# Two attention layers on one core: the preparation of the weights reordered, and next-stage weights loaded ahead of two barriers

## The chip, the core and the metric

The kernel runs on one core of a Trainium2 chip, as one program. The metric is the device time of one execution in microseconds (us), the median of some runs. TensorE (PE in the profile) multiplies matrices, VectorE (DVE), ScalarE (ACT) and GpSimd (POOL) work on elements, and SyncE (SP) issues the DMA transfers. PEld is TensorE's loading of weights, which runs beside its matmuls; SPq is SP's queue.

## The reference

The input `x` has 8 batches of 512 channels and 32 x 32 = 1024 positions. Two layers follow one another, all in float32:

```python
# layer 0: 8 heads of 64 channels
n = group_norm(x)                                  # 32 groups
q, k, v = split(qkv_w @ n)                         # per head
x1 = x + out_w @ (softmax(q.T k / sqrt(512)) v) + out_b
# layer 1: one head of 512 channels
h = group_norm(x1)
q, k, v = wq @ h + bq, wk @ h + bk, wv @ h + bv
out = x1 + wp @ (softmax(q.T k / sqrt(512)) v) + bp
```

## The kernel before

The program has three stages, each a block of five instruction streams (one for each engine) with a barrier of all engines behind it. The order of the instructions is written out by hand, and engines wait for one another by semaphores. SP issues every DMA, in the order in which it is written, and a wait of SP holds back all that stands behind it.

To keep the precision of float32, an operand is split in two parts of type float32r: `hi` is the rounded value (ScalarE) and `lo` the difference (VectorE). A product of two split operands is three matmuls (`three`, L421 to L423).

**Stage 1, `split_weights`.** Sixteen chunks of weights of layer 0 (128 x 512 each, in 4 groups) are loaded into `raw`, split into `both` (`hi(g)`, `lo(g)`), and stored to `w_split_dram` (2 MB a group). For layer 1 the weights are multiplied with one another beforehand: M_V is `wv` times `wp`, M_G is `wq` times `wk`, whose rows TensorE first brings into order by transpositions (L295). Both products are float32 matmuls into `prod`, a tile of four PSUM banks (L275 and L302); ScalarE copies them to `pairs`, and SP stores them to `w_pairs_dram`. `bias_columns` (L282) makes three columns of biases. Besides, the first batch of `x` is normalised: statistics on VectorE, two tiny matmuls (L360, L376), then `n_hi` (ScalarE), `tile_mid` (VectorE, L405) and `n_lo` (GpSimd, L416). SP waits for all its stores before the barrier.

**Stage 2, `attend_heads`.** For each of 8 batches the four pairs of heads take 8 steps of 128 queries each, 32 steps, in a pipeline of 34. At its head, for batch 0 alone, SP loads `w_qk` (L586) and `w_vo` (L590) from `w_split_dram`; TensorE projects four quarters of the keys and four of the queries (`project`); each is split and copied by four DMAs to `k_both` or `q_both` (`copy_item`, L600 and L602). Then come `scores(0, 0)` and `scores(0, 1)` (L737), then the value products `project_v(0)` to `project_v(7)` with further scores in between. At the end of a batch `project_out` makes four outputs, VectorE adds the residual (L1000), and SP stores `x1` (L631). After the last batch SP waits for the stores of `x1` before the barrier.

**Stage 3, `attend_single`.** For each of 8 batches TensorE makes queries with M_G (`project_q`), values with M_V (`project_v`), scores, transpositions and sums. Before the first batch, SP loads the eight chunks of M_G and M_V (L1208), ScalarE and VectorE split them into `w_g` and `w_m` (L1378, L1453), and VectorE adds up the keys' bias in eight passes over 1024 columns (`dot_part`, `key_bias_dot`, L1468 and L1471) before `q_lo` (L1457). The second value product waits for both.

## Time and profile before

| | |
|---|---|
| median of 3 runs | 3496.41 us (3494.99 to 3497.30) |
| profiled execution | 3500.24 us, of which its span, first to last instruction, is 3498.4 us |
| mean granted clock of TensorE | 0.991 of full speed |
| instructions | 58907 |

Times in the rows are us from the start of the span. In a timeline row stand the start, the length, the engine, the line, the operation, out<-in, the form, and in brackets the idle time of the engine just before it and what ended it. Digits are left out of tile names: `x` can be `x1` in DRAM, `w_v` is `w_v1`, and `pt_hi` at the head of stage 2 holds the first keys and queries.

### The profile page before, as it was taken

What the parts mean: (1) busy time and instruction counts of PE and PEld (TensorE: products, weight loads), DVE (VectorE), ACT (ScalarE), POOL (GpSimd) and SP (SyncE); (2) the same over time, 40 slices, a digit from 0 to 9 for tenths busy, and PEclk for the clock granted to TensorE, in tenths of its full rate; (3) what the DMA queues carried; (4) which work ended last, traced back from release to release, by engine and by line L of the source; (5) the groups of instructions that cost most, each with busy time, mean ns of one, the idle gap of its engine ahead of it and who ended that gap; (6) DMA issues with size and microseconds to landing.
All of it is one profiled execution on the core that took longest, in us unless ns stands there. A gap on an engine that the chain in (4) does not pass through costs nothing. (4 is left out here: it accounts for less than half of the span.)

```text
span 3498.4 us, 58907 instructions
## 1 busy us (share of the span) xinstructions
PE 3382.5 (97%) x22656; PEld 3057.7 (87%) x22656; DVE 2067.4 (59%) x3491; ACT 1851.3 (53%) x3543; POOL 1077.9 (31%) x976
## 2 busy tenths in 40 slices
PE   6999999999999999999999999989999999999999
PEld 4898898898899899889889889869898999989998
DVE  2587487487488578568658748753434434344332
ACT  2588488488478578658748848832222222222221
POOL 1245145145234434424524514511120211202110
PEclk8999999999999999999999999999999999999999
DMA  6432532533434433343343253231112211122101
GB/s 262 127 95 70 158 99 77 157 84 96 133 91 103 130 93 99 93 131 98 80 150 91 75 158 90 72 108 44 67 43 67 73 49 61 43 67 73 49 25 37
DMA packets 197718, 324.88 MB, mean 93 GB/s; under 512 B 22976, under 2 KB 154176, under 8 KB 195648
## 3 DMA queue, kind: packets, MB, share of 16 engines
q1 hardware_dynamic: 197440, 321.11, 31.2%
q8 instruction: 182, 2.98, 0.4%
q14 instruction: 96, 0.79, 0.1%
HBM read 176.31 MB, written 44.04 MB: 63 GB/s over the span
## 5 line engine op out<-in xcount | busy, mean ns | idle before, releaser
L1071 POOL TENSOR_SCALAR probs<-probs,inverse 128x1024 f32<-128x1024 f32 x512 | 575.5, 1126 | 1127.1 <-DVE inverse L990 1127.0
L994 DVE TENSOR_TENSOR pt_lo<-turn,pt_hi 128x512 fp32r<-128x512 f32 x1024 | 700.3, 685 | 88.2 <-ACT pt_hi L886 65.3
L886 ACT ACTIVATE pt_hi<-turn 128x512 fp32r<-128x512 f32 x1024 | 611.3, 597 | 141.2 <-PE turn L753 120.9
L878 ACT ACTIVATE probs<-slot,neg_max 128x1024 f32<-128x1024 f32 x512 | 569.8, 1113 | 205.2 <-DVE neg_max L984 205.2
L753 PE MATMUL turn<-tables,probs 128*128 128x128 f32 x4096 | 619.4, 274 | 45.6 <-DVE pt_lo L994 40.0
L984 DVE TENSOR_REDUCE neg_max<-slot 128x1 f32<-128x1024 f32 x512 | 619.4, 1211 | 9.3 <-PE slot L737 7.6
L753 PEld LDWEIGHTS turn<-tables,probs 128*128 128x128 f32 x4096 | 487.0, 141 | 131.1 <-POOL probs L1071 43.2
L737 PE MATMUL slot<-k_both,q_both 128*128 128x512 f32 x2048 | 560.8, 396 | 8.8 <-DMA q_both<-pt_hi 7.5
L769 PE MATMUL mix<-pt_hi,vt 128*128 128x256 f32 x2048 | 494.7, 323 | 3.5 <-DVE pt_lo L994 2.4
L769 PE MATMUL mix<-pt_lo,vt 128*128 128x256 f32 x2048 | 410.8, 282 | 0.0
L737 PEld LDWEIGHTS slot<-k_both,q_both 128*128 128x128 f32 x2048 | 353.8, 190 | 58.9 <-DMA q_both<-pt_hi 7.7
L1597 POOL TENSOR_SCALAR probs<-probs,inverse 128x1024 f32<-128x1024 f32 x64 | 71.8, 1123 | 933.9 <-DVE inverse L1516 933.9
L769 PEld LDWEIGHTS mix<-pt_hi,vt 128*128 128x128 f32 x2048 | 309.8, 191 | 6.8 <-DVE pt_lo L994 4.1
L769 PEld LDWEIGHTS mix<-pt_lo,vt 128*128 128x128 f32 x2048 | 315.6, 189 | 0.0
L421 PE MATMUL mix<-n_hi,w_qk 128*128 128x256 f32 x1024 | 291.4, 285 | 12.3 <-POOL n_lo L416 7.3
L421 PE MATMUL mix<-pt_hi,v_hi 128*128 128x256 f32 x1024 | 292.4, 286 | 1.4 <-DVE pt_lo L1520 1.4
L423 PE MATMUL mix<-n_hi,w_qk 128*128 128x256 f32 x1024 | 290.5, 284 | 0.0
L422 PE MATMUL mix<-pt_lo,v_hi 128*128 128x256 f32 x1024 | 290.5, 284 | 0.0
L423 PE MATMUL mix<-pt_hi,v_lo 128*128 128x256 f32 x1024 | 290.5, 284 | 0.0
L422 PE MATMUL mix<-n_lo,w_qk 128*128 128x256 f32 x1024 | 290.0, 283 | 0.0
L1410 ACT ACTIVATE pt_hi<-turn 128x512 fp32r<-128x512 f32 x128 | 76.5, 598 | 357.1 <-PE turn L1318 357.1
L990 DVE RECIPROCAL inverse<-total 128x1 f32<-128x1 f32 x512 | 83.8, 164 | 232.7 <-ACT probs L878 230.8
(144 smaller groups left out, 6411.9 us busy)
## 6 DMA issues: line engine op xcount, KB each, us to landing
q_both<-stage SPq DMA_DIRECT2D x496, 128.0 KB, 2.4
x_in<-x SPq DMA_DIRECT2D x120, 512.0 KB, 4.1
w_qk<-w_split_dram SPq DMA_DIRECT2D x64, 512.0 KB, 3.9
w_vo<-w_split_dram SPq DMA_DIRECT2D x64, 512.0 KB, 4.9
k_both<-stage SPq DMA_DIRECT2D x496, 64.0 KB, 2.0
probs<-x SPq DMA_DIRECT2D x32, 512.0 KB, 5.2
x<-probs SPq DMA_DIRECT2D x32, 512.0 KB, 5.5
y<-x SPq DMA_DIRECT2D x32, 512.0 KB, 4.1
```

The lines of the kernel that those rows point to most:

```text
L421: nc.tensor.matmul(out, w_hi, m_hi, start=first, stop=False)
L422: nc.tensor.matmul(out, w_hi, m_lo, start=False, stop=False)
L423: return nc.tensor.matmul(out, w_lo, m_hi, start=False, stop=last)
L737: mm = nc.tensor.matmul(slot[:, at, cols], q_both[:, e, part, qs], k_both[:, g % 2, e, cols], start=(part == 0), stop=(part == 1))
L753: mm = nc.tensor.transpose(turn[:, a % 2, jj, t * P:(t + 1) * P], probs[:, tile_of(2 * (c // 2) + t, c % 2), j * P:(j + 1) * P], ident)
L769: mm = nc.tensor.matmul(mix[:, c % 2, 0:QU], vt[:, 2 * a + jj, h, :], part[:, a, jj, :], start=(k == 0 and a + jj == 0), stop=(k == 1 and ...
L878: nc.scalar.activation(probs[:, k, :], slot[:, r.slot(("S", i, e)), :], ACT.Exp, bias=neg_max[:, k:k + 1], accum_out=total[:, k:k + 1]).th ...
L886: nc.scalar.activation(pt_hi[:, a], turn[:, a % 2], ACT.Copy).then_inc(turn_hi, 1)
L984: nc.vector.tensor_reduce(neg_max[:, k:k + 1], slot[:, r.slot(("S", i, e)), :], AX_X, ALU.max, negate=True).then_inc(max_ready, 1)
L990: nc.vector.reciprocal(inverse[:, k:k + 1], total[:, k:k + 1]).then_inc(inverse_ready, 1)
L994: nc.vector.tensor_tensor(pt_lo[:, a], turn[:, a % 2], f(pt_hi[:, a]), ALU.subtract).then_inc(turn_lo, 1)
L1071: nc.gpsimd.tensor_scalar(probs[:, k, :], probs[:, k, :], inverse[:, k:k + 1], 1.0, ALU.mult, ALU.mult).then_inc(probs_ready, 1)
```

## The change

In stage 1 the eight pieces of `wv` and `wp` (128 x 512) are loaded first, each pair with a semaphore of its own, and TensorE begins product V with the first pair: the loop over the contraction (`mt`) is now the outer one. `raw` has four buffers, one for each group. The transpositions go in four halves, two of them through a PSUM tile of their own (`flip`), and VectorE copies the second matrix's rows. The products are split into `hi` and `lo` right out of PSUM, into buffers that live through all stages (`w_a`, `w_b`, `w_c`), and stored so; stage 3 splits nothing. `tile_mid` of the first batch goes from VectorE to GpSimd. The first `w_qk` is loaded in stage 1, into `w_b`, and SP no longer waits for its stores before the barrier, but at the head of stage 2. There, in batch 0, `project_v(0)` and `project_v(1)` come ahead of the first scores. `w_a` is `w_vo` in stage 2 and M_V in stage 3, `w_b` is `w_qk` and then half of M_G, `w_c` is one of the two halves of `k_both` and then the other half of M_G; in the last batch SP loads them behind their last reader, and it no longer waits for the stores of `x1` before the barrier, but behind it.

```diff
@@ split_weights
-        raw = sb("w_raw", [P, 2, 4, HALF])
+        raw = sb("w_raw", [P, GROUPS_OF_4, 4, HALF])
...
+        flip = ctx.enter_context(nc.psum_tensor("w_flip", [P, 2, HALF], F32))
...
+            for mt in range(KT):
+                sp.dma_start(wv[:, mt], w_in[:, W_V1 + mt, :]).then_inc(pair_in[mt], 16)
+                sp.dma_start(wp[:, mt], w_in[:, W_P1 + mt, :]).then_inc(pair_in[mt], 16)
             for i in range(KT):
                 sp.dma_start(first_x[:, i], x[0, i * P:(i + 1) * P, :]).then_inc(x_loaded[i], 16)
...
+            store(0)
+            store_product(0, M_V, 0, m_stored)
+            store_product(1, M_V, 1, m_stored)
+            store(1)
+            sp.wait_ge(m_stored, 32)
+            sp.wait_ge(w_stored[0], 16)
+            load_qk(0, W_QK + 1)
+            load_qk(1, W_QK)
+            store(2)
+            store(3)
+            store_product(2, M_G, 0, g_stored)
+            store_product(3, M_G, 1, g_stored)
...
             hi(0)
+            product_hi(M_V, 0)
+            product_hi(M_V, 1)
+            q_rows(0)
+            q_rows(1)
             hi(1)
             for ct in range(KT):
                 norm.tile_hi(act, 0, ct, first_x[:, ct], n_hi[:, ct])
...
+            hi(2)
+            hi(3)
+            product_hi(M_G, 0)
+            product_hi(M_G, 1)
...
+            lo(0)
             dve.wait_ge(group_full, 2)
...
+            product_lo(0, M_V, 0)
+            product_lo(1, M_V, 1)
             norm.coefficients(dve, 0, 0)
-            for ct in range(KT):
-                norm.tile_mid(dve, 0, ct, first_x[:, ct])
-            for g in range(2, GROUPS_OF_4):
+            k_rows(0)
+            k_rows(1)
+            for g in range(1, GROUPS_OF_4):
                 lo(g)
...
+            for mt in range(KT):
+                pe.wait_ge(pair_in[mt], 32)
+                for ct in range(KT):
+                    last = product(ct, wv, wp, [mt])
+            last.then_inc(prod_done, 1)
...
+            flips(wq, 0, flip)
+            bias_columns(0, wp, V_BV)
+            norm.var_matmul(pe, 0, group[:, 1]).then_inc(group_full, 1)
+            pe.wait_ge(prod_lo, 1)
+            flips(wq, 1, prod[:, 0:2])
+            pe.wait_ge(q_rows_copied, 1)
+            flips(wk, 0, flip)
+            pe.wait_ge(prod_lo, 2)
+            flips(wk, 1, prod[:, 2:4])
+            pe.wait_ge(q_rows_copied, 2)
+            pe.wait_ge(k_rows_copied, 2)
...
-                norm.tile_lo(pool, 0, ct, first_x[:, ct], n_hi[:, ct], n_lo[:, ct])
+                norm.tile_mid_and_lo(pool, 0, ct, first_x[:, ct], n_hi[:, ct], n_lo[:, ct])
@@ attend_heads
-            load_qk(K_SLOT, W_QK + 1)
-            load_qk(Q_SLOT, W_QK)
+            sp.wait_ge(g_stored, 32)
+            for k in range(2):
+                sp.wait_ge(w_stored[k], 16 * (CHUNKS // 8))
             for c in range(4):
                 load_vo(c, W_V, v_loaded)
...
+                if last:
+                    sp.wait_ge(slot_full, r.full(b, ("S", 3 * JT - 1, 1)))
+                    sp.dma_start(f(w_bc[1][:]), pairs_dram[:, M_G, 2:4]).then_inc(g_loaded, 16)
+                    sp.wait_ge(proj_full, b * ITEMS + ITEMS)
+                    sp.dma_start(f(w_bc[0][:]), pairs_dram[:, M_G, 0:2]).then_inc(g_loaded, 16)
                 for m in range(KT):
                     residual(m)
...
                 for m in range(KT):
-                    if not last:
-                        sp.wait_ge(slot_full, r.full(b, ("OUT", m)))
+                    sp.wait_ge(slot_full, r.full(b, ("OUT", m)))
+                    if last:
+                        sp.dma_start(f(w_vo[:, m]), pairs_dram[:, M_V, m]).then_inc(m_loaded[m], 16)
+                    else:
                         load_vo(m, W_V, v_loaded)
...
-            for m in range(KT):
-                sp.wait_ge(y_stored[m], 16 * B)
...
+                if b == 0:
+                    project_v(0)
+                    project_v(1)
                 scores(0, 0)
                 scores(0, 1)
-                project_v(0)
-                project_v(1)
+                if b > 0:
+                    project_v(0)
+                    project_v(1)
@@ attend_single
-            for i, (w, which, kt) in enumerate(chunks):
-                sp.dma_start(staged(i), pairs_dram[:, which, kt]).then_inc(w_loaded[i], 16)
+            for m in range(KT):
+                sp.wait_ge(x1_stored[m], 16 * B)
...
             pe.wait_ge(norm.lo_done, B * KT + KT)
-            pe.wait_ge(w_lo, KT)
+            pe.wait_ge(g_loaded, 32)
             project_q(U, 0, 0).then_inc(slot_full, 1)
-            pe.wait_ge(w_lo, 2 * KT)
+            for kt in range(KT):
+                pe.wait_ge(m_loaded[kt], 16)
...
-            for i in range(2 * KT):
-                split_lo(i)
             dve.wait_ge(norm.lo_done, B * KT + KT)
```

Three places in the order of instructions, before and after. The first is all of stage 1 on TensorE, before (one row is a group of like instructions; `w_prod` is the products' tile, `first_group` the norm's):

```order
L360 MATMUL first_group<-norm_mean_var,tables 128x4
L376 MATMUL first_group<-norm_var,tables 128x4
L275 MATMUL w_prod<-w_p,w_v 128x512 x16
L282 MATMUL w_bias<-vecs,w_p 128x1 x16
L295 MATMUL w_prod<-tables,w_q 128x128 x16
L295 MATMUL w_prod<-tables,w_k 128x128 x16
L302 MATMUL w_prod<-w_k_rows,w_q_rows 128x512 x16
L282 MATMUL w_bias<-vecs,w_k_rows 128x1 x16
L282 MATMUL w_bias<-vecs,w_q_rows 128x1 x16
```

And with the change:

```order
L312 MATMUL w_prod<-w_p,w_v 128x512 x16
L409 MATMUL first_group<-norm_mean_var,tables 128x4
L320 MATMUL w_flip<-tables,w_q 128x128 x8
L327 MATMUL w_bias<-vecs,w_p 128x1 x16
L425 MATMUL first_group<-norm_var,tables 128x4
L320 MATMUL w_prod<-tables,w_q 128x128 x8
L320 MATMUL w_flip<-tables,w_k 128x128 x8
L320 MATMUL w_prod<-tables,w_k 128x128 x8
L312 MATMUL w_prod<-w_k_rows,w_q_rows 128x512 x16
L327 MATMUL w_bias<-vecs,w_k_rows 128x1 x16
L327 MATMUL w_bias<-vecs,w_q_rows 128x1 x16
```

Product V has moved ahead of the norm's two matmuls, the transpositions are in four halves, and one half goes ahead of the first bias columns.

The second place is SP's end of stage 1 and head of stage 2, before (the branches are the barrier; `w_split_dram` and `w_pairs_dram` hold the split chunks and the products):

```order
L180 DMA w_split_dram<-w_split 128x4096 x2
L198 DMA w_pairs_dram<-w_pairs 128x2048 x2
L127 UNCONDITIONAL_BRANCH
L576 UNCONDITIONAL_BRANCH
L586 DMA w_qk<-w_split_dram 128x1024 x2
L590 DMA w_vo<-w_split_dram 128x1024 x4
```

And with the change, where `w_a` is `w_vo`, `w_b` is `w_qk` and `w_c` the first half of `k_both`:

```order
L191 DMA w_pairs_dram<-w_b 128x2048
L191 DMA w_pairs_dram<-w_c 128x2048
L187 DMA w_split_dram<-w_split 128x4096
L194 DMA w_b<-w_split_dram 128x1024 x2
L187 DMA w_split_dram<-w_split 128x4096 x2
L191 DMA w_pairs_dram<-w_a 128x2048 x2
L128 UNCONDITIONAL_BRANCH
L623 UNCONDITIONAL_BRANCH
L637 DMA w_a<-w_split_dram 128x1024 x4
L647 DMA w_c<-pt_hi 64x256 x16
```

The loads of `w_qk` have moved ahead of the barrier and of the stores of two groups, and the products' stores are four.

The third place is VectorE's head of stage 3, before:

```order
L1453 TENSOR_TENSOR w_g<-probs,w_g 128x512 x4
L1453 TENSOR_TENSOR w_m<-probs,w_m 128x512 x4
L1468 TENSOR_SCALAR key_bias_dot<-n_hi,turned_vecs 128x1024
L1471 SCALAR_TENSOR_TENSOR key_bias_dot<-n_hi,turned_vecs,key_bias_dot 128x1024 x3
L1471 SCALAR_TENSOR_TENSOR key_bias_dot<-n_lo,turned_vecs,key_bias_dot 128x1024 x4
L1457 SCALAR_TENSOR_TENSOR q_lo<-slot,turned_vecs,q_hi 128x256 x4
```

And with the change:

```order
L1512 TENSOR_SCALAR key_bias_dot<-n_hi,turned_vecs 128x1024
L1515 SCALAR_TENSOR_TENSOR key_bias_dot<-n_hi,turned_vecs,key_bias_dot 128x1024 x3
L1515 SCALAR_TENSOR_TENSOR key_bias_dot<-n_lo,turned_vecs,key_bias_dot 128x1024 x4
L1501 SCALAR_TENSOR_TENSOR q_lo<-slot,turned_vecs,q_hi 128x256 x4
L1529 TENSOR_TENSOR v_lo<-slot,v_hi 128x1024
L1536 COPY key_bias<-mix 128x8
```

The eight splits of the products are gone from there, and the passes for the keys' bias come first.

## Rows read from the trace of the kernel before

**Rows 1.** The page's first part: busy time, share of the span, instructions.

```profile
PE 3382.5 (97%) x22656; PEld 3057.7 (87%) x22656; DVE 2067.4 (59%) x3491; ACT 1851.3 (53%) x3543; POOL 1077.9 (31%) x976
```

**Rows 2.** The timeline from 0 to 100 us, all engines.

```profile
5.55 2.19 ACT L213 ACTIVATE w_split<-w_raw 128x512 fp32r<-128x512 f32 x4 [3.55 <-DMA w_raw<-w_in]
...
6.35 0.44 SPq L191 DMA_DIRECT2D w_k<-w_in  x1
...
17.88 0.59 PE L376 MATMUL first_group<-norm_var,tables 128*128 128x4 f32 x2 [0.85 <-DVE norm_var L372]
...
18.64 16.55 PE L275 MATMUL w_prod<-w_p,w_v 128*128 128x512 f32 x32 [0.17 <-DMA w_p<-w_in]
...
35.03 4.61 PE L282 MATMUL w_bias<-vecs,w_p 128*128 128x1 f32 x32
...
42.50 3.65 PE L295 MATMUL w_prod<-tables,w_q 128*128 128x128 f32 x16 [2.86 <-ACT w_pairs L223]
...
51.56 1.88 ACT L226 ACTIVATE w_k_rows<-w_prod 128x2048 f32<-128x2048 f32 x1 [3.50 <-PE w_prod L295]
...
53.49 15.70 PE L302 MATMUL w_prod<-w_k_rows,w_q_rows 128*128 128x512 f32 x32 [1.97 <-ACT w_k_rows L226]
...
80.44 0.16 DVE L262 COPY turned_vecs<-w_bias 128x8 f32<-128x8 f32 x1
...
81.10 0.79 SPq L586 DMA_DIRECT2D w_qk<-w_split_dram  x2
...
85.26 0.58 PE L421 MATMUL mix<-n_hi,w_qk 128*128 128x256 f32 x1 [4.94 <-DMA w_qk<-w_split_dram]
```

**Rows 3.** DMA issues from 0 to 100 us: count, size each, median us to landing.

```profile
w_split_dram<-w_split SPq DMA_DIRECT2D x4, 2048.0 KB, 11.0
...
w_k<-w_in SPq DMA_DIRECT2D x1, 1024.0 KB, 17.4
```

**Rows 4.** Stretches: PE, PEld, DVE, ACT, POOL busy, then PEclk, DMA share, GB/s.

```profile
54.40:58.20 3.80, 3.80 (x6) 1.54 (x5) 0.00 (x0) 0.00 (x0) 0.00 (x0) 0.55 0.00 0
...
2318.50:2330.80 12.30, 0.00 (x0) 0.02 (x1) 4.11 (x6) 3.23 (x6) 0.00 (x0) 0.60 0.64 200
```

**Rows 5.** The timelines of SP, TensorE and ScalarE at the head of stage 2.

```profile
89.10 10.13 SPq L600 DMA_DIRECT2D k_both<-pt_hi  x16
...
106.02 3.52 PE L737 MATMUL slot<-k_both,q_both 128*128 128x512 f32 x8 [7.50 <-DMA q_both<-pt_hi]
...
112.32 0.60 ACT L868 ACTIVATE vt<-turn 128x512 fp32r<-128x512 f32 x1 [0.28 <-PE turn L423]
...
115.04 0.60 ACT L868 ACTIVATE vt<-turn 128x512 fp32r<-128x512 f32 x1 [2.12 <-PE turn L423]
```

**Rows 6.** The timelines of VectorE, TensorE and ScalarE around the second barrier.

```profile
2318.49 1.28 DVE L1000 SCALAR_TENSOR_TENSOR probs<-slot,vecs,probs 128x1024 f32<-128x1024 f32 x1 [4.16 <-PE slot L423]
...
2330.81 0.55 PE L421 MATMUL slot<-n_hi,w_g 128*128 128x256 f32 x1 [12.36 <-DVE w_g L1453]
...
2333.59 0.81 DVE L1468 TENSOR_SCALAR key_bias_dot<-n_hi,turned_vecs 128x1024 f32<-128x1024 f32 x1
...
2338.51 1.57 ACT L1382 ACTIVATE q_hi<-slot,turned_vecs 128x256 fp32r<-128x256 f32 x4 [5.56 <-PE slot L423]
...
2343.56 1.65 DVE L1457 SCALAR_TENSOR_TENSOR q_lo<-slot,turned_vecs,q_hi 128x256 fp32r<-128x256 f32 x4
...
2345.32 0.47 PE L421 MATMUL slot<-w_m,n_hi 128*128 128x512 f32 x1 [1.38 <-DVE q_lo L1457]
```

**Rows 7.** The timeline again: VectorE's subtractions of 2048 elements in stage 1.

```profile
33.11 3.77 DVE L235 TENSOR_TENSOR w_split<-w_raw,w_split 128x2048 fp32r<-128x2048 f32 x1 [2.91 <-ACT w_split L210]
...
40.62 2.29 DVE L235 TENSOR_TENSOR w_split<-w_raw,w_split 128x2048 fp32r<-128x2048 f32 x1 [3.74 <-ACT w_split L210]
```

**Rows 8.** The page's costliest groups: busy, mean ns, idle before.

```profile
L421 PE MATMUL mix<-n_hi,w_qk 128*128 128x256 f32 x1024 | 291.4, 285 | 12.3 <-POOL n_lo L416 7.3
...
L421 PE MATMUL mix<-pt_hi,v_hi 128*128 128x256 f32 x1024 | 292.4, 286 | 1.4 <-DVE pt_lo L1520 1.4
```

More of the change, by code:

```diff
@@ L1191, in x_count @@
             return b * (8 * 2 * KT) + 16 * (k // 2 + 1)
-        chunks = [(w, which, kt) for w, which in ((w_g, M_G), (w_m, M_V)) for kt in range(KT)]
-        def staged(i):
-            return probs[:, i // 2, (i % 2) * HALF:(i % 2 + 1) * HALF]
         block = ctx.enter_context(nc.Block())
@@ L1256, in project_q @@
                         rows = slice(m * P, (m + 1) * P)
[L1257 removed]
+                        mm = three(nc, slot[:, at, m * QU:(m + 1) * QU], w_g[kt][:, 0, rows], w_g[kt][:, 1, rows],
                                    n_his[par][:, kt, cols], n_los[par][:, kt, cols], kt == 0, kt == KT - 1)
```

217 lines of the change are left out of this document (109 added, 108 removed).

## The prediction

> **What bounds the kernel now.** The page's first part comes first: TensorE is busy for 97% of the span [rows 1]. A change that takes no matmul away can only win where TensorE stands idle, so the next view is the list of what TensorE waited for, stretch by stretch, and then the timeline of those stretches. Three places stand out, and the change touches all three. In stage 1 TensorE does two weight products and some transpositions, with gaps, and starts its first product only at 18.64 us; stage 2's first matmul comes at 85.26, after 4.94 us of waiting for its weights [rows 2]. At the head of stage 2 TensorE waits 7.50 us for the first query copy, until 106.02 [rows 5]. Between stages 2 and 3 it is idle for 12.36 us until 2330.81, and its second value product starts only at 2345.32, behind VectorE's `q_lo` [rows 6]. From there on TensorE is the chain to the end, so an earlier start is worth its full length. The sum is three differences of start times.
>
> **Stage 1: product V first.** The first 1 MB load was issued at 0.72 and ScalarE went on with it at 5.55; `wk`, 8 MB into the queue, landed at 6.35 + 17.4 = 23.75 [rows 2, 3]. So 7 MB took 18.2 us, 2.6 us per MB. The first piece of `wv` and `wp` is 0.5 MB at the head of the queue: 5.55 − 1.3 = 4.25 us. A further piece lands each 1.3 us and TensorE needs some 4 us for one, so only the first is waited for. The product took 35.03 − 18.64 = 16.4 us, its slow head included [rows 2]: done at 20.7. The mean matmul (0.6, as the variance one at 17.88) ends at 21.3, and its statistics are ready by then: 4 MB are in by 13.4, and VectorE no longer has `lo(0)` ahead of them. `wk` now has 7 MB to its end, so it lands at 23.75 − 2.6 = 21.15, just in time.
>
> Then, on TensorE: 8 transpositions (3.65/16 = 0.23 each: 1.8) to 23.1; the first 16 bias columns (4.6) to 27.7; the variance matmul to 28.3 [rows 2]. Now it waits for VectorE: reading the variance (0.3 with the handovers) and `product_lo` of the first half, for which the nearest row is VectorE's 128x1024 pass out of PSUM, 1.28 [rows 6]: 29.9. The other 24 transpositions (5.5) end at 35.4. The last copy of `wk_rows` has half the 2048 elements that took ScalarE 1.88 [rows 2], so 0.94, or 1.28 by the VectorE row; I take 1.28: 36.7. From product G to stage 2's first DMA it was 81.10 − 53.49 = 27.6 us [rows 2], and nothing in it changes: 64.3. There `w_qk` is already in SBUF, so TensorE starts at about 64.4, where it started at 85.26. **Term 1: 20.9 us.** Bounds: the start waits for a whole MB (5.55, −1.3) and product G runs as long as product V (−0.9), so 18.7 below; above, transpositions at the higher clock (half of 5.5, +2.7) and no slow head in G (the stretch 54.40 to 58.20 stood at 0.55 of the clock, that is 1.2 GHz of 2.4 nearly throughout [rows 4], so half of 3.8, +1.9): 25.5.
>
> What I cost at nothing: the four `tile_mid` that move from VectorE to GpSimd, the split of the products (ScalarE and VectorE, instead of the copies), the 2 MB more of stores. Cover: product G and the bias columns, up to 64. Their end is the store queue: 10 MB of loads, 12 MB of stores and 1 MB of `w_qk` at 2.6 us per MB, from 2.95 on, are through at 62.8. SP waits for these stores at the head of stage 2, ahead of the `w_vo` loads and of the `k_both` copies. Before, the first copy was issued at 89.10, 3.8 us after TensorE's start [rows 5], so now it is due at 68.2; four `w_vo` loads take 1.6 (0.79 for two [rows 2]); the stores may land until 66.6. Past that, each us is lost.
>
> **The rule that speaks against this part** is what VectorE and GpSimd do to each other. VectorE's 128x2048 subtraction took 3.77 us while GpSimd was at work and 2.29 alone [rows 7]. Three such subtractions now meet GpSimd's longer list, 1.5 us more each, 4.5 in all: about 67.3 instead of 62.8 for the stores, some 0.7 past the limit. I take 0, since the first two store and the queue can be filled in between; the upper bound is 4.6, if the landing also takes the median 11.0 us of the big stores [rows 3] after product G's second half is split at about 55.7, 66.7 plus 4.5. The Trainium skill (SBUF — State Buffer, "Who interferes with whom") says that a VectorE instruction with two SBUF inputs and a GpSimd instruction that reads SBUF exclude each other for the whole instruction. The 3.77 agrees with a block, and by the rule the sum would be 41.2 less 0.7 to 4.6; without it, 41.2.
>
> **The head of stage 2.** From TensorE's start to the first scores it was 106.02 − 85.26 = 20.8 us, of which the last 7.50 was waiting: SP issues 16 key copies in 10.13 us and then the queries' [rows 5], and that pace stays. Now `project_v(0)` and `project_v(1)` run inside the wait. One takes 115.04 − 112.32 = 2.72 us [rows 5], two 5.4, which fit. The 8 score matmuls took 3.5 us after the long wait [rows 5]; at the pace of `project_v`, 12 matmuls of the same width in 2.72, they take 1.8. With 2.1 us of waiting left instead of 7.5 I take the fast pace: 1.6 more. **Term 2: 7.0 us**, 5.4 at the old pace.
>
> **The barrier into stage 3.** VectorE's last residual ends at 2318.49 + 1.28 = 2319.8 [rows 6]. It no longer waits for SP's stores and eight loads, nor for eight splits. Over the first barrier, VectorE's last instruction ended at 80.60 and SP was at work at 81.10 [rows 2], so 0.5 us: VectorE starts `key_bias_dot` at 2320.3 instead of 2333.59, and TensorE `project_q`. From the first dot to the end of `q_lo` it is 2345.21 − 2333.59 = 11.6 us [rows 6]: 2331.9. TensorE for its part has 48 matmuls of 256 columns and `project_v(0)` with 24 of 512, each 5.4 by the pace above: 2331.2, so VectorE decides by a little and TensorE goes on at 2332.0 where it did at 2345.32. **Term 3: 13.3 us.** If the clock stays low over the idle stretch, `project_q` takes 7.7 (2330.81 to 2338.51 [rows 6]) and TensorE is through at 2333.5: 11.8. The last `w_vo` load, now issued at 2318.5 ahead of the last two stores, has 7 us until it is needed. SP's `x_in` and `y` loads start where they did, well ahead of their readers.
>
> **Sum:** 20.9 + 7.0 + 13.3 = 41.2 us. The profiled execution took 3500.2 (span 3498.4) and would take 3459.0; it stood 3.8 above the median of the runs, so I expect 3496.4 − 41.2 = **3455.2 us**.
>
> **Rivals.** *Half clock at both restarts:* for it speaks that product G, after a wait of only 2 us for the rows, had the stretch at 0.55 [rows 4]; against it, that TensorE is busy longer before either wait here. It costs 1.6 and 1.5: 3458.3. The Trainium skill (TensorE: Matmul & The Clock Gate, "HAM oscillation") tells of runs of matmuls that each begin slowly because of waits for data between them. The mean of 0.60 over 2318.50 to 2330.80 [rows 4] agrees for a long wait; no run here shows a wait of 2 us after a long busy stretch.
>
> *Late stores:* the 4.6 us above, at SP's wait at the head of stage 2: 3459.8.
>
> *The barrier itself is slow:* TensorE and VectorE always had a DMA to wait for there, which would hide a slow start. TensorE's first matmul came 4.2 us after SP's first DMA [rows 2]. If both barriers need that, 8.4 are lost: 3463.6. SP's 0.5 us over the same barrier speaks against it. In this case the loads ahead of the barriers bring little of what they are for.
>
> *Faster clock in stage 1:* the 4.6 us of term 1's upper bound: 3450.6.
>
> *Slower:* weights, keys and the stage 3 tiles lie elsewhere in SBUF. If that made each of the 8 x 34 steps of stage 2 longer, it decides from (41.2 + 7)/272 = 0.18 us per step; 0.2 would give 3509.6. Against it: matmuls of one form take 285 and 286 ns on quite different tiles [rows 8].
>
> **How the numbers follow.** Chances: the forecast 0.50, half clock 0.18, late stores 0.13, faster clock 0.10, slow barrier 0.07, slower tiles 0.02. From 3449.5 to 3462 leaves out the last two. A difference of 0.2%, 7 us, is about what a measurement of this kernel can tell from none; all cases but the last are far faster, and I leave 0.01 for no change.
>
> **What would show it.** Product V starts near 4.3 and G near 36.7; TensorE's first `mix` matmul comes near 64.4 without a wait for `w_qk`; SP's first `w_vo` load directly behind the barrier, not later than 66.6; two value products ahead of the scores and about 2 us of waiting between; `key_bias_dot` 0.5 us after the last residual, and no wait for `w_g`. Wrong it would be if TensorE waits for `product_lo` or `wk_rows` much longer than 1.3 us, if SP is late with the copies, or if the steps of stages 2 and 3 have changed their length.

## The result and the profile after

The changed kernel took 3465.07 us (median of 4, 3459.1 to 3467.89), the kernel before 3496.86 beside it: a ratio of 0.9905 [0.9891, 0.9919], 31.8 us less. The forecast was 3455.2 with a range to 3462: right in direction, 9.9 us too low. The profiled execution took 3465.01 us, of which 3463.1 are its span, 35.3 below the span of before. The profiled execution of before stood 3.8 us above its median; an experiment below shows where.

TensorE does the same matmuls in a shorter span; this line of the page's first part answers to [rows 1].

```profile
PE 3382.0 (98%) x22656; PEld 3059.2 (88%) x22656; DVE 2067.4 (60%) x3485; ACT 1845.7 (53%) x3537; POOL 1087.8 (31%) x980
```

The timelines of TensorE and SP in stage 1 and into stage 2 answer to [rows 2]. Product V starts at 4.17, G at 36.74, stage 2's first matmul at 63.02.

```profile
4.17 16.14 PE L312 MATMUL w_prod<-w_p,w_v 128*128 128x512 f32 x32 [4.17 <-DMA w_p<-w_in]
...
22.42 1.09 PE L320 MATMUL w_flip<-tables,w_q 128*128 128x128 f32 x8 [1.99 <-DMA w_k<-w_in]
...
36.74 13.97 PE L312 MATMUL w_prod<-w_k_rows,w_q_rows 128*128 128x512 f32 x32 [1.41 <-DVE w_k_rows L278]
...
57.78 1.45 SPq L191 DMA_DIRECT2D w_pairs_dram<-w_a  x2
...
63.02 0.55 PE L470 MATMUL mix<-n_hi,w_b 128*128 128x256 f32 x1 [0.95 <-PEq L128]
...
69.25 1.75 SPq L637 DMA_DIRECT2D w_a<-w_split_dram  x4
...
71.04 10.35 SPq L647 DMA_DIRECT2D w_c<-pt_hi  x16
```

Product G is 13.97 us long, where it took 15.70. SP, however, begins its `w_vo` loads (into `w_a`) only at 69.25, 6.2 us after TensorE's start: until then it waits for the stores of M_G, issued at 57.78. The DMA issues from 0 to 100 us (count, size each, median us to landing) answer to [rows 3].

```profile
w_pairs_dram<-w_a SPq DMA_DIRECT2D x2, 1024.0 KB, 8.9
...
w_k<-w_in SPq DMA_DIRECT2D x1, 1024.0 KB, 13.5
...
w_c<-pt_hi SPq DMA_DIRECT2D x16, 64.0 KB, 3.8
```

Why the stores of M_G are late stands in the timelines of VectorE and GpSimd, which answer to [rows 7].

```profile
36.51 5.49 DVE L266 TENSOR_TENSOR w_split<-w_raw,w_split 128x512 fp32r<-128x512 f32 x4
...
41.93 3.12 DVE L262 TENSOR_TENSOR w_split<-w_raw,w_split 128x2048 fp32r<-128x2048 f32 x1
...
36.30 1.19 POOL L459 TENSOR_SCALAR first_x<-first_x,norm_a,norm_b 128x1024 f32<-128x1024 f32 x1 [6.35 <-ACT n_hi L448]
...
42.99 4.26 POOL L465 TENSOR_TENSOR n_lo<-first_x,n_hi 128x1024 fp32r<-128x1024 f32 x1
...
48.52 2.36 POOL L465 TENSOR_TENSOR n_lo<-first_x,n_hi 128x1024 fp32r<-128x1024 f32 x1
...
54.12 2.30 DVE L296 TENSOR_TENSOR w_pair_bias<-vecs 128x4 f32<-128x4 f32 x1
```

GpSimd begins its first `tile_mid` 0.2 us ahead of VectorE's `lo(1)`, and the two then take turns: `lo(1)` takes 5.49, an `n_lo` of GpSimd 4.26 or 2.36, and an operation on 4 elements 2.30. `store(1)` follows `lo(1)`, ScalarE's `hi(3)` waits for that store, VectorE's `lo(3)` follows `hi(3)`, and product G is split behind `lo(3)` and the operation on 4 elements.

The timelines of ScalarE and TensorE at the head of stage 2 answer to [rows 5].

```profile
79.07 0.38 ACT L912 ACTIVATE pt_hi<-mix 128x256 fp32r<-128x256 f32 x1 [8.09 <-DMA w_c<-pt_hi]
...
79.96 0.58 PE L470 MATMUL mix<-n_hi,w_b 128*128 128x256 f32 x1 [6.54 <-DVE pt_hi L1027]
...
87.48 0.60 ACT L925 ACTIVATE vt<-turn 128x512 fp32r<-128x512 f32 x1 [2.36 <-PE turn L472]
...
90.00 1.98 PE L790 MATMUL slot<-w_c,q_both 128*128 128x512 f32 x8
...
90.20 0.60 ACT L925 ACTIVATE vt<-turn 128x512 fp32r<-128x512 f32 x1 [2.12 <-PE turn L472]
```

The wait has moved: TensorE no longer waits for the queries' copy ahead of the scores, but 6.54 us within the projections, since ScalarE's fifth item (which reuses the first one's buffer) waits 8.09 for the first key's copies. Scores come 27.0 us behind TensorE's start, where they came 20.8 behind it. Behind the 6.54 us TensorE's clock stands at half (third figure from the end):

```profile
80.00:82.00 2.00, 2.00 (x9) 2.00 (x10) 0.43 (x1) 0.33 (x1) 0.00 (x0) 0.50 0.41 98
```

The timelines around the second barrier answer to [rows 6], the stretches behind (the clock is the third figure from the end) to [rows 4].

```profile
2296.01 1.28 DVE L1061 SCALAR_TENSOR_TENSOR probs<-slot,vecs,probs 128x1024 f32<-128x1024 f32 x1 [4.16 <-PE slot L472]
...
2298.09 0.81 DVE L1512 TENSOR_SCALAR key_bias_dot<-n_hi,turned_vecs 128x1024 f32<-128x1024 f32 x1 [0.79 <-PEq L478]
...
2298.32 0.35 PE L470 MATMUL slot<-n_hi,w_b 128*128 128x256 f32 x1 [2.35 <-PEq L478]
...
2308.07 1.65 DVE L1501 SCALAR_TENSOR_TENSOR q_lo<-slot,turned_vecs,q_hi 128x256 fp32r<-128x256 f32 x4
...
2318.40 1.03 ACT L1445 ACTIVATE v_hi<-slot 128x1024 fp32r<-128x1024 f32 x1 [6.08 <-PE slot L472]
```

```profile
38.00:44.00 6.00, 6.00 (x15) 2.66 (x14) 6.00 (x5) 3.40 (x3) 5.92 (x3) 1.00 0.34 141
...
2299.00:2302.00 3.00, 3.00 (x16) 3.00 (x15) 2.93 (x3) 0.00 (x0) 0.00 (x0) 0.50 0.99 407
```

VectorE goes on 0.8 us after its last residual, TensorE after 2.35 us of idling. Its clock, still full at 2298.3, stands at 0.50 from 2299 to 2302.

### The profile page after: what moved, and what is told of

It reads as the page before. It is cut to its first block and busy times, and to the rows that moved or that the text cites. A ratio compares the mean times of both kernels' runs of the same rounds, so it can differ in the third digit from the quotient of the medians.

```text
span 3463.1 us, 58902 instructions
## 1 busy us (share of the span) xinstructions
PE 3382.0 (98%) x22656; PEld 3059.2 (88%) x22656; DVE 2067.4 (60%) x3485; ACT 1845.7 (53%) x3537; POOL 1087.8 (31%) x980
## 5 line engine op out<-in xcount | busy, mean ns | idle before, releaser
L470 PE MATMUL mix<-n_hi,w_b 128*128 128x256 f32 x1024 | 292.0, 285 | 12.7 <-DVE pt_hi L1027 6.5
L472 PE MATMUL mix<-n_hi,w_b 128*128 128x256 f32 x1024 | 291.1, 284 | 0.0
L471 PE MATMUL mix<-n_lo,w_b 128*128 128x256 f32 x1024 | 290.7, 284 | 0.0
L790 PE MATMUL slot<-k_both,q_both 128*128 128x512 f32 x1024 | 282.5, 398 | 0.0
L790 PE MATMUL slot<-w_c,q_both 128*128 128x512 f32 x1024 | 279.4, 396 | 1.3
```

What stands on the lines that cost most here:

```text
L470: nc.tensor.matmul(out, w_hi, m_hi, start=first, stop=False)
L471: nc.tensor.matmul(out, w_hi, m_lo, start=False, stop=False)
L472: return nc.tensor.matmul(out, w_lo, m_hi, start=False, stop=last)
L790: mm = nc.tensor.matmul(slot[:, at, cols], q_both[:, e, part, qs], k_both[g % 2][:, e, cols], start=(part == 0), stop=(part == 1))
```

## The experiments

Each kernel was timed beside the kernel before on the same chip, so the table gives medians as us below that. The other columns are of the one profiled execution: when GpSimd's first `tile_mid` began after VectorE's `lo(1)`, how long `lo(1)` took, TensorE's first matmul of stage 2 (T0), the first scores behind T0, and the time from the last residual to the second `v_hi` of stage 3.

| kernel | below before | GpSimd after lo(1) | lo(1) | T0 | scores | residual to v_hi |
|---|---|---|---|---|---|---|
| before (three executions) | | | | 84.8 to 85.3 | 20.5 to 20.8 | 34.2 to 35.1 |
| changed | 31.8 | -0.21 | 5.49 | 63.0 | 27.0 | 22.4 |
| changed, once more | 31.6 | -0.22 | 5.49 | 66.4 | 27.4 | 22.3 |
| GpSimd later | 37.4 | 2.60 | 2.49 | 62.1 | 25.3 | 22.2 |
| keys first | 34.8 | 0.31 | 3.33 | 63.9 | 25.3 | 22.3 |
| old order | 29.6 | 0.01 | 3.33 | 60.0 | 25.1 | 22.3 |
| GpSimd later, old order | 31.3 | 2.60 | 2.49 | 58.8 | 24.5 | 22.3 |
| stores before the barrier | 31.1 | 0.68 | 2.49 | 62.4 | 22.1 | 27.8 |
| filled gap | 34.5 | -0.03 | 5.49 | 61.1 | 30.6 | 21.2 |
| GpSimd later, keys first | 38.7 | 2.60 | 2.49 | 63.8 | 23.6 | 21.2 |
| these two, filled gap | 37.3 | 2.59 | 2.49 | 61.5 | 24.6 | 21.2 |
| GpSimd later, tiny loads | 38.2 | 2.60 | 2.49 | 63.2 | 21.0 | 21.2 |
| GpSimd later, spread loads | 33.6 | 2.60 | 2.49 | 64.0 | 25.7 | 21.2 |
| GpSimd later, ScalarE's queue | 34.7 | 2.60 | 2.49 | 58.8 | 26.6 | 22.3 |
| GpSimd later, two and two | 37.5 | 2.60 | 2.49 | 60.4 | 25.1 | 22.3 |
| the same, filled gap | 39.9 | 2.59 | 2.49 | 62.3 | 22.3 | 21.2 |

In a row of one execution an earlier T0 is partly lost again, as the stores and copies behind it don't come earlier with it; the medians carry 4 or 5 executions and are uncertain by about 4.5 us (the intervals of the ratios reach some 0.0013 to either side), the difference of two of them by about 6.

**GpSimd later.** The theory is that the late stores come from GpSimd's and VectorE's taking turns.

```diff
             norm.power(pool, group_read, 2)
+            pool.wait_ge(lo_done, 2)
             for ct in range(KT):
                 norm.tile_mid_and_lo(pool, 0, ct, first_x[:, ct], n_hi[:, ct], n_lo[:, ct])
```

> The changed kernel, but GpSimd's four pairs (tile_mid, n_lo) of the first batch wait until VectorE has done lo(1). Theory A (VectorE and GpSimd exclude each other in stage 1: lo(1) took 5.49 us instead of 2.49, so store(1), hi(3), lo(3) and the product's stores come late, and SP waits for them at the head of stage 2 ahead of the key copies): lo(1) back to 2.5 us, the last product store landed by about 64 instead of 69.2, first key copy 3.9 us after TensorE's first projection instead of 8.0, first scores 21 to 22 us after it instead of 27.0; about 6 us less than the changed kernel, some 3459 us. Rival B (the store queue is simply full: 12 MB of stores and 1 MB of w_qk need until 69 whatever the engines do): landing at 68 to 69 as now, no gain, 3465.

It took 3458.67 us, 0.9891 [0.9878, 0.9905] of before. The timelines of VectorE, SP, ScalarE and TensorE:

```profile
36.92 2.49 DVE L266 TENSOR_TENSOR w_split<-w_raw,w_split 128x512 fp32r<-128x512 f32 x4
...
65.14 1.75 SPq L638 DMA_DIRECT2D w_a<-w_split_dram  x4
...
75.59 0.39 ACT L913 ACTIVATE pt_hi<-mix 128x256 fp32r<-128x256 f32 x1 [5.81 <-DMA w_c<-pt_hi]
...
76.49 0.58 PE L471 MATMUL mix<-n_hi,w_b 128*128 128x256 f32 x1 [4.25 <-DVE pt_hi L1028]
```

The `w_vo` loads come 28.0 us behind product G's start instead of 32.5: for the stores the theory stands. The scores, due at 21 to 22 us, came at 25.3: ScalarE still waits 5.81 us for the first key's copies, and TensorE (the last row) 4.25, with its clock at 0.50 from 76 to 82 us. The median gains 5.6 (37.4 less 31.8), which the uncertainty covers; between the two profiled executions the scores come 2.6 us earlier (90.0 and 87.4).

**Keys first.** SP issues the copies of the first two keys ahead of the wait for the stores.

```diff
-            sp.wait_ge(g_stored, 32)
...
-            for c in range(4):
-                load_vo(c, W_V, v_loaded)
             for n in PER_PAIR:
+                if n == K + 2:
+                    sp.wait_ge(g_stored, 32)
...
+                    for c in range(4):
+                        load_vo(c, W_V, v_loaded)
                 copy_item(None, 0, n)
```

> The changed kernel, but SP issues the first two key quarters' copies ahead of its wait for the stores and of the w_vo loads. Theory A (the wait holds back the copies, and the w_vo loads issued right ahead of them delay their landing): first key copy 3.9 us after TensorE's first projection though the stores land at 69 as before; the fifth projection's split is not held by the first copy's landing; first scores about 23.5 us after the first projection instead of 27.0; 3.5 us less than the changed kernel, 3461.5 us. Rival (the head of stage 2 is bound by SP's pace of issuing or by the w_vo landing, not by the wait): scores at 27 as now, 3465.

It took 3461.3 us, 0.9901 [0.9888, 0.9915], near the expected time, but 3.0 us against the changed kernel lie within the uncertainty, and the trace has the gain only in part: the first six items were free, the seventh and eighth then waited for copies behind the loads, until 84.0 and 85.0, and TensorE waited 2.5 us for `w_vo` in the value products. The scores came 25.3 us behind T0, not 23.5. The run below with both edits shows this apart from GpSimd.

**Old order.** In the first batch the scores stand ahead of the value products again, with and without the later GpSimd.

```diff
-                if b == 0:
-                    project_v(0)
-                    project_v(1)
                 scores(0, 0)
                 scores(0, 1)
-                if b > 0:
-                    project_v(0)
-                    project_v(1)
+                project_v(0)
+                project_v(1)
...
```

(The values' `hi` and `lo` on ScalarE and VectorE go back in the same way.)

> The changed kernel, but in batch 0 the first two value products stand behind the first scores again, as before the change. With the copies late as they are, the first query copy lands at about 87 to 88 and the scores would start there instead of at 90.0, but 5.4 us of value products come after them: 2.7 to 4.5 us more than the changed kernel, 3468 to 3469.5. Rival (the order is worth its forecast whatever the copies do): 7.0 more, 3472. Rival (the order is worth nothing, as TensorE is held elsewhere): 3465.

> GpSimd waits for lo(1) as in pool_later, and the old order of scores and value products as in old_order. With the stores in time this prices the order as the prediction did: TensorE waits some 7.5 us for the first query copy and has the scores at 1.2 GHz, 7.0 us more than pool_later, so 3466 if that comes to 3459. Rival: if the copies stay late, the difference to pool_later is that of old_order to the changed kernel, 2.7 to 4.5 us.

They took 3466.49 us, 0.9917 [0.9903, 0.993], and 3464.84, 0.9908 [0.9895, 0.9922]. With the stores in time the order is worth 6.2 us (37.4 less 31.3; the four times of either kernel do not overlap), near the 7.0 of term 2; with the late stores about 2 (31.8 less 29.6), which the medians can't tell from nothing. By the traces, ScalarE's first `pt_hi` of the steps comes 7.3 us later behind T0 in the old order with the stores in time (53.2 and 45.9) and 5.3 with the late ones (52.9 and 47.6); T0 itself was some 3 us earlier in both executions of the old order, and from the start of the span the differences are 4.0 and 2.3. So the order does what it was credited with where SP is in time; how much is left of it with the late stores stays open.

**Stores before the barrier.** SP waits for the stores of `x1` ahead of the second barrier again.

```diff
+            for m in range(KT):
+                sp.wait_ge(y_stored[m], 16 * B)
```

> SP waits for the stores of x1 ahead of the barrier into stage 3 again, as in the kernel before; all else as changed. Theory: TensorE and VectorE go on when the barrier lets them, so the wait that was taken out is worth what it lasted. In the changed kernel SP's first x_in load, which stands behind that wait, comes at 2303.02, and VectorE's key_bias_dot at 2298.09: 4.9 us later, 3470.0, with the first matmul of stage 3 at about 2303.2 instead of 2298.32. Rival: TensorE is held by something else there (the clock and VectorE's eight dots take as long whenever they start, but some of it is made up while the loads land earlier for them); then less than 2 us, at most 3467.

It took 3467.02 us, 0.9916 [0.9903, 0.993]. The median is only 0.7 us worse against before than the changed kernel's; taken alone it would fit the rival as well, and the uncertainty covers both. The profiled execution (3463.67) had the luck of a free `lo(1)`, so its stretches have to be read apart. VectorE, GpSimd, SP and TensorE:

```profile
37.13 2.49 DVE L266 TENSOR_TENSOR w_split<-w_raw,w_split 128x512 fp32r<-128x512 f32 x4
...
37.81 2.71 POOL L459 TENSOR_SCALAR first_x<-first_x,norm_a,norm_b 128x1024 f32<-128x1024 f32 x1 [6.34 <-ACT n_hi L448]
...
65.44 1.75 SPq L637 DMA_DIRECT2D w_a<-w_split_dram  x4
...
76.12 0.39 PE L470 MATMUL mix<-n_hi,w_b 128*128 128x256 f32 x1 [2.17 <-DVE pt_hi L1029]
...
2296.16 0.81 DVE L1514 TENSOR_SCALAR key_bias_dot<-n_hi,turned_vecs 128x1024 f32<-128x1024 f32 x1 [5.84 <-PEq L478]
```

At the barrier VectorE now waits 5.84 instead of 0.79, and from the last residual to the second `v_hi` it takes 27.8 instead of 22.4: the wait was worth 5.4 us by the trace, as the theory has it. And in stage 1 GpSimd came 0.7 us behind `lo(1)`: this time it was GpSimd's operation that took 2.71 instead of 1.19, the `w_vo` loads came at 65.44, and the scores 22.1 us behind T0, with 2.17 us of waiting on TensorE and its clock at 1.00 behind (76 to 82 us), although the same loads stood ahead of the copies. In the changed kernel as it stands, a few tenths of a us decide who waits.

**Filled gap.** Twelve matmuls that nobody reads stand in TensorE's gap ahead of stage 3.

```diff
                 if not last:
                     project(b, STEPS + LAG + 2, PAIRS, LATE)
+                else:
+                    pe.wait_ge(mix_read, b * STEPS + STEPS)
+                    for i in range(12):
+                        nc.tensor.matmul(mix[:, 0, 0:QU], o_hi[:, 0, 0:P], o_hi[:, 0, 0:QU], start=True, stop=True)
```

> The changed kernel, with 12 matmuls of 256 columns that nobody reads, on TensorE behind the last output of stage 2, so that the 2.35 us in which TensorE stands idle ahead of stage 3 become about 1 us. Theory: the clock went to half from 2298.9 to 2302 because TensorE stood idle; with the gap filled it stays at full speed, the queries take 5.8 instead of 7.5 us, VectorE's q_lo decides, and 1.5 us come back: 3463.5. Rival: the clock falls without regard to so short a gap, and the windows behind 2298.9 stand at 0.5 again: 3465.0, or a little more if the dummy matmuls hold up the barrier.

It took 3463.56 us, 0.9903 [0.989, 0.9917]. TensorE's first matmul of stage 3, and the stretch behind it:

```profile
2298.66 0.36 PE L470 MATMUL slot<-n_hi,w_b 128*128 128x256 f32 x1 [0.92 <-PEq L478]
```

```profile
2299.00:2303.00 4.00, 4.00 (x36) 4.00 (x35) 3.89 (x4) 0.00 (x0) 0.00 (x0) 1.00 0.80 324
```

The clock stays at 2.4 GHz and the stretch to the second `v_hi` is 1.1 us shorter than the changed kernel's. The median can't show that much.

**GpSimd later and keys first; the same with the gap filled.**

> Both edits together: GpSimd begins its tile_mid behind VectorE's second lo, and SP issues the copies of the first two keys ahead of its wait for the stores and of the w_vo loads. Theory: with the stores in time, what is left of the loss at the head of stage 2 is that the first key copies land behind 2 MB of w_vo loads (5.8 us of waiting on ScalarE for them in the run with the later GpSimd). Without it the first scores come about 21 us behind TensorE's start, with the two value products inside the wait, 4 us earlier than with the later GpSimd alone: 3454.5, and no wait of ScalarE for w_c at the first copies. Rival: the key copies share the queues with the w_vo loads in any order, and what the first two gain the next two lose (they were held at 84 us in the run with the keys first): 3458 to 3459, as with the later GpSimd alone.

> GpSimd later, first keys ahead of the w_vo loads, and the 12 matmuls that fill the gap ahead of stage 3. If the three losses are separate (late stores, key copies behind the w_vo loads, half clock at the second restart) the gains add: 6.4 + 4 + 1.5 off the changed kernel's 3465.0, so 3453. If only the later GpSimd counts, 3458.7.

They took 3459.4 us, 0.9891 [0.9878, 0.9905], and 3460.83, 0.9895 [0.9882, 0.9909]. By the trace the rival of the first holds in the main: its sixth item was free, its seventh waited 8.21 us for copies that stood behind the loads, and TensorE waited 2.3 us for `w_vo`; of the 4 us expected, the scores show 1.7 (25.3 and 23.6). The medians (38.7 and 37.4) can't decide it. The second gained nothing: its scores took 3.48 us at about half the clock (0.58 from 86 to 88 us) instead of 2.08, and ahead of stage 3 the first's clock had not fallen either. The first's TensorE there and the stretch behind,

```profile
2293.70 0.36 PE L471 MATMUL slot<-n_hi,w_b 128*128 128x256 f32 x1 [2.26 <-PEq L479]
```

```profile
2294.00:2298.00 4.00, 4.00 (x36) 4.00 (x35) 3.89 (x4) 0.00 (x0) 0.00 (x0) 1.00 0.83 336
```

After 2.3 us of idling, then, the clock falls in some executions and not in others. The table's last column tells: 22.2 to 22.4 where it fell, 21.2 where it did not. Leaving aside the kernel with the stores ahead of the barrier, it fell in 8 of the 11 profiled executions with the gap as it is, and in none of the 3 with the gap filled; that the filler holds it up is likely, on few executions.

**The changed kernel once more**, unchanged.

> The changed kernel itself once more, beside the next three. Its four times went from 3459.1 to 3467.9, over 8 us, where the two kernels with the later GpSimd stayed within 3.3. Theory: whether GpSimd's tile_mid falls on VectorE's lo(1) is decided anew in each execution (in the run with the stores ahead of the barrier it did not, and the w_vo loads came at 65.4 instead of 69.3); then the times lie in that wide band again, with a median near 3464 and a lowest near 3459, and the profiled execution's lo(1) is 5.49 with the w_vo loads at 69, or 2.49 with them at 65. Rival: the spread is that of the loads at the start and has nothing to do with it; then the times lie apart while lo(1) is 5.49 and the w_vo loads come at 69 all the same.

It took 3465.3 us, from 3455.0 to 3468.95, 0.9904 [0.9887, 0.992]. The band is as wide as expected, 14 us, where the kernel before stayed within 4. Its profiled execution, the slowest (3468.95), had `lo(1)` at 5.49 and the `w_vo` loads 32.6 us behind product G, as the first one had. The 3.9 us by which it is longer than that one have another cause: G began at 40.27 instead of 36.74, as `wk` landed 0.7 us later, the first eight transpositions took 1.97 us instead of 1.09 and the bias columns behind them 6.83 instead of 4.79, with the clock at 0.50 from 24 to 36 us. Between these two executions the difference is thus the rival's, a spread of the start. That `lo(1)` differs between executions shows only in the table, across kernels that are alike up to there.

**Tiny loads.** What do 2 MB ahead of the key copies cost?

```diff
-                load_vo(c, W_V, v_loaded)
+                sp.dma_start(f(w_vo[0:1, c]), scratch[0:1, W_V + c]).then_inc(v_loaded[c], 16)
```

> The later GpSimd, and of the four w_vo loads ahead of the first key copies only the first of 128 partitions each (the values of the first batch are left out of the computation so). It prices what 2 MB ahead of the key copies cost. Theory: the copies then land about 2 us after their issue, as before the change, ScalarE's fifth item waits under 1 us, the two value products lie inside the wait, and the first scores come 21 to 22 us behind TensorE's start instead of 25: 3 to 4 us faster than the later GpSimd alone, 3455. Rival: what holds the copies is the tail of the stores or SP's late start (its w_vo loads at 65.1): 3458 to 3459 as with the later GpSimd.

It took 3458.74 us, 0.9889 [0.9874, 0.9904]. TensorE's timeline, and the DMA issues between 62 and 90 us:

```profile
84.25 2.08 PE L791 MATMUL slot<-w_c,q_both 128*128 128x512 f32 x8 [2.09 <-DMA q_both<-pt_hi]
```

```profile
w_c<-pt_hi SPq DMA_DIRECT2D x16, 64.0 KB, 2.0
```

The copies land after 2.0 us as before the change, the scores come 21.0 us behind T0, and ahead of them TensorE waits 2.09 us for the queries: just the picture of term 2. The head is 4.3 us shorter than with the later GpSimd alone: TensorE waits 2.2 us less (2.09 and 4.25), and what it does besides takes 18.9 us instead of 21.1, as its clock stays at 1.00 from 68 us on. So half of the 4.3 is the slower clock behind the longer wait, and with the stores ahead of the barrier, where that wait was 2.17 us, the scores came only 1.1 later than here (22.1 and 21.0). The median shows 0.8 (38.2 less 37.4), with an uncertainty that holds all of it.

**Spread loads, ScalarE's queue.** Two ways to keep the loads from standing ahead of the copies: one behind each quarter of the keys, or issued by ScalarE.

```diff
             for n in PER_PAIR:
                 copy_item(None, 0, n)
+                if n < K + 4:
+                    load_vo(n - K, W_V, v_loaded)
```

> The later GpSimd, and the four w_vo loads of the first batch one behind each quarter of the keys instead of all ahead of them. A quarter's four copies take SP 2.5 us to issue; 0.25 MB of keys and 0.5 MB of w_vo are 2 us at 2.6 us per MB. Theory (SP's queue is worked off in order, and it is the backlog of 2 MB that makes the first key copies late): there is no backlog at this pace, the first copies land after 2 to 3 us, w_vo is in by about 78, in time for the value products, and the first scores come 21 to 22 us behind TensorE's start: 3455. Rival: the sum of the bytes counts, wherever they stand: what the first keys gain the later ones and the queries lose, 3458.5.

```diff
                 item_hi(None, n, 0, n)
+                if n == K + 1:
+                    act.wait_ge(g_stored, 32)
...
+                    for c in range(4):
+                        act.dma_start(f(w_vo[:, c]), scratch[:, W_V + c]).then_inc(v_loaded[c], 16)
```

> The later GpSimd, and the four w_vo loads of the first batch issued by ScalarE behind its second item instead of by SP ahead of the key copies. Theory (the copies wait for their turn in SP's queue): in a queue of their own the loads no longer stand ahead of the copies; the first copies land after 2 to 4 us, ScalarE's fifth item hardly waits, the first scores come 21 to 23 us behind TensorE's start, 3455 to 3456. Rival: the 16 DMA engines share their time between the queues, the copies are as late as behind the loads: 3458.5; or ScalarE's own waiting and issuing delays its items, then as much or more.

They took 3463.35 us, 0.9905 [0.9889, 0.9922], and 3462.21, 0.9899 [0.9884, 0.9913]: both worse than the later GpSimd alone by the median, though within the uncertainty. TensorE with the spread loads, then ScalarE with the loads in its own queue:

```profile
81.14 0.50 PE L471 MATMUL turn<-w_a,n_hi 128*128 128x512 f32 x1 [1.30 <-DMA w_a<-w_split_dram]
...
84.60 0.80 PE L471 MATMUL turn<-w_a,n_hi 128*128 128x512 f32 x1 [2.50 <-DMA w_a<-w_split_dram]
```

```profile
74.74 0.38 ACT L908 ACTIVATE pt_hi<-mix 128x256 fp32r<-128x256 f32 x1 [5.16 <-DMA w_c<-pt_hi]
```

Spread over four quarters, the loads are too late for the value products (1.30 and 2.50 us of waiting), where the theory had them in time. In ScalarE's queue the copies are held for 5.16 us all the same: it is not the place in SP's queue that counts but the traffic, the rival; TensorE waited 3.60 us and ran at 0.50 of its clock from 76 to 80 us. The Trainium skill (DMA: Bandwidth & Descriptors, "Issuing engines are not separate DMA queues") says that transfers issued by different engines run on the same 16 DMA engines and interleave there; this run agrees.

**Two and two.** Two loads behind each of the first two quarters, and the same with the gap filled.

```diff
                 copy_item(None, 0, n)
+                if n < K + 2:
+                    load_vo(2 * (n - K), W_V, v_loaded)
+                    load_vo(2 * (n - K) + 1, W_V, v_loaded)
```

> The later GpSimd, and two w_vo loads behind each of the first two quarters of the keys, none ahead of them. A quarter's copies and two loads are 1.25 MB, 3.3 us at 2.6 us per MB, and take SP 3.6 us to issue, so no backlog builds up; the last load is issued about 11 us behind TensorE's start, 5 earlier than where the loads were spread over four quarters (TensorE waited 1.3 and 2.5 us for w_vo there). Theory: no wait for w_vo, ScalarE's items held by little, first scores 22 us behind TensorE's start: 3 us faster than the later GpSimd alone, about 3455.5. Rival: SP's issue of the loads between the keys delays the later keys and the queries by what the first ones gain: 3458.5.

> The same with the 12 matmuls of 256 columns that nobody reads ahead of stage 3. The clock behind the second barrier then stays at full speed in every execution (without them it fell in most), 1.2 us by the traces: 3454.5. If the filling costs what it brings, the same as without it.

They took 3459.04 us, 0.9895 [0.988, 0.991], and 3456.68, 0.989 [0.9874, 0.9907], the fastest kernel of the study against its own before. TensorE waited for no `w_vo` in either. In the first, T0 came at 60.4 and SP's first copy only at 66.4, behind the stores, so the early start was of no use, and TensorE's wait of 4.04 us was followed by the half clock (0.50 from 78 to 80 us); in the second the scores came 22.3 us behind T0. Against before, its median is some 8 us lower than the changed kernel's, yet the intervals overlap: that it is the faster one is likely, not shown.

**The kernel before, twice more**, unchanged and profiled.

> The kernel before, profiled once more. Its first profiled execution stood 3.8 us above the median. If one of the three places carries the excess, then here one of these is about 3 to 4 us shorter: TensorE's start in stage 2 (85.26), from there to the first scores (20.8), from the last residual to the second value product's v_hi (34.2); the forecast's term for that place was too large by as much. If all three stand as they were, within 1 us, the excess lies in the steady stretches, which the change doesn't touch, and nothing of it belongs to a term.

> The kernel before, profiled a third time, for the same question; with two executions besides the first it shows which of the three stretches differs between executions, and by how much.

They took 3496.44 and 3500.39 us. TensorE in the first of them:

```profile
85.01 0.58 PE L421 MATMUL mix<-n_hi,w_qk 128*128 128x256 f32 x1 [4.81 <-DMA w_qk<-w_split_dram]
...
105.49 3.58 PE L737 MATMUL slot<-k_both,q_both 128*128 128x512 f32 x8 [7.30 <-DMA q_both<-pt_hi]
```

All three places stand as they were in [rows 2, 5, 6], within 1 us. The 3.8 us lie in the steady stretches: 1.9 between ScalarE's first `pt_hi` of the steps and the last residual (2184.8 and 2182.9), 1.5 in stage 3 (1145.7 and 1144.2). So no term was read from an untypical row.

## Why the prediction was wrong, point by point

The execution of before at 3496.44 stands at the median, as the profiled one of the changed kernel does. Between these two the spans differ by 31.5 us: 22.0 up to T0, 0.6 from there to ScalarE's first `pt_hi` of the steps (48.2 and 47.6), -2.5 to the last residual (2182.9 and 2185.4), 11.9 from there to the second `v_hi` (34.3 and 22.4), -0.5 in stage 3. The forecast had 20.9 + 7.0 + 13.3 = 41.2.

- **Term 1, 20.9, came to 22.0.** The chain held nearly to the number: product V at 4.17 (4.3), G at 36.74 (36.7), T0 at 63.02 (64.4). The difference is the case "no slow head in G" of the upper bound, which came true: 1.00 of the clock from 38 to 44, and 13.97 us instead of 15.70. What the forecast did not have is the spread: in the runs above G began between 35.3 and 40.3, T0 lay between 58.8 and 66.4; the 3.5 us between the two executions of the changed kernel are mostly the clock ahead of G.
- **"What I cost at nothing", the late stores, is the step that failed.** The 4.5 us that VectorE and GpSimd cost each other were worked out and then set to 0, on the ground that the queue could be filled in between. But `hi(3)` waits for `store(1)`, and that stands behind the very `lo(1)` that took 5.49: nothing is in between (DMA share 0.00 from 40 to 42 us). The stores of M_G were issued 21.0 us behind G, with the later GpSimd 15.3; of these 5.7, 3.0 come from `lo(1)`, 0.6 from `lo(3)` and 2.1 from the operation on 4 elements, which the forecast did not count. The `w_vo` loads came 32.5 us behind G instead of 28.0: the 4.5 was right in size, though not made up of three times 1.5. The first copy came 8.0 us behind T0 instead of 3.8. The rule that I had set against the change decided, and its rival (0.13) happened. The Trainium skill (SBUF — State Buffer, "Who interferes with whom") adds that the order of issue decides who is blocked; the table agrees, as `lo(1)` took 5.49 when GpSimd was first, 2.49 when it came 0.7 us later, and 3.33 when it came up to 0.3 later.
- **Term 2, 7.0, came to 0.6, and the stores are only part of it.** "That pace stays" was wrong too. The four loads were counted with the 1.6 us that SP takes to issue them, not with the 2 MB that the copies then stand behind: 5.2 us at the forecast's own 2.6 us per MB. Before, these loads were out 7 us ahead of the first copy; now they are out directly ahead of it. In the changed kernel TensorE waited 6.54 us where the forecast left 2.1, and its own work up to the scores took 20.4 us where 20.8 less 2.1 leaves 18.7. The tiny loads price the second cost, with the slower clock that follows from it: 25.3 to 21.0. Both costs gone, the head is what the forecast said; what the 2 MB cost differs between executions (4.3 and 1.1 us above).
- **Term 3, 13.3, came to 11.9.** The barrier costs 0.8 instead of 0.5, and `project_q` ran at half clock, as the rival had it (11.8). Where the clock stayed up, the stretch is 21.2 and the term 13.0 or 13.1. The rival's other half, at the head of stage 2, happened too, but not where the forecast had it: the scores took 1.98 us, at full clock, and the half clock came within the projections, behind the 6.54 us of waiting. TensorE's own work there took 1.5 us more than with the tiny loads (20.4 and 18.9); the rival had 1.6. It is part of what term 2 lost, and came of the longer wait.
- **The base.** Subtracting from the median was right. The 3.0 us that the changed kernel took longer in the steady stretches stay open: that of stage 2 took 2182.9 to 2184.8 in the three executions of before and 2183.3 to 2185.8 in the thirteen changed ones with the value products first, so it may be nothing but spread.
- **The other rivals.** A slow barrier did not happen (TensorE 0.95 us behind its last matmul at the first, VectorE 0.8 at the second), nor slower tiles: the 128x256 matmuls of the projections take 285 ns as in [rows 8].

The sum of what was missed against the forecast: 6.4 in term 2, 1.4 in term 3, 3.0 in the steady stretches, less 1.1 in term 1, is 9.7.

## What to carry to other kernels

A cost that has been worked out is not to be set to zero for a cover that has not been followed to its end: name the wait behind which the delayed transfer stands. Count a transfer by its bytes and not by the time to issue it: here small copies behind 2 MB landed after 3.8 to 4.0 us in the median instead of 2.0; a load that is taken out of a wait ahead of the critical copies has to be placed again. Where two engines that hinder one another are released within some tenths of a us, order them by a wait: here one line brought the stores forward by 4.5 us in the trace. The times of the nine kernels with it lie within 1.4 to 6.3 us each, those of the six timings without it within 5.8 to 14.

## What the runs showed of the hardware

VectorE and GpSimd took turns by whole instructions even where one was tiny: a product of two SBUF tiles of 128x4 elements took 2.30 us beside an `n_lo`, and 0.16 in the run with the later GpSimd. TensorE's clock fell from 2.4 to 1.2 GHz about the restart from an idle stretch of 2.3 us (in the changed kernel some 0.5 us behind it), in most executions but not in all, and that cost 1.1 us. At the head of stage 2 the first matmul behind TensorE's wait took 0.58 us, at half clock, in the eight executions where that wait within the projections lasted 3.6 to 8.3 us, and 0.39, at full clock, behind 2.17 and 2.45 us. All 36 runs of the kernel before that stood beside the others lie within 9.6 us (3493.25 to 3502.84), the eight of the changed one within 14. Who comes first, GpSimd or VectorE, has a part in that, as the narrower bands with the added wait suggest; the clock in stage 1 has another.
